# Two-layer sign convolution: conv1 and adds by PSUM bank, means read from PSUM, means matmul ahead of the next conv0

### Which function is being tuned?

```python
x = x + depthwise_conv3x3(sign(group_norm(x)), sign(kernel0))    # layer 0
x = x + depthwise_conv3x3(sign(group_norm(x)), sign(kernel1))    # layer 1
# group_norm: 32 groups of 8 channels; mean and variance over height, width and the 8 channels
# sign(v) = 1 where v >= 0, else -1; padding SAME with zeros
```

### What does the change do?

Conv1, the adds and the waits of conv0 on the adds go by four parts of two channels (a bank) in place of two halves of four channels. The means of layer 1 are read by the sign operations straight from PSUM, from the last bank's spare columns; the copy to SBUF holds only the two columns for layer 0, and VectorE doesn't wait for it. TensorE brings the means of pair p+1 right behind conv1 of pair p, ahead of all of conv0 of pair p+2.

```diff
+MEANS_CHANNEL = GROUP - BANK_CHANNELS
+PARTS = tuple(range(c, c + BANK_CHANNELS) for c in range(0, GROUP, BANK_CHANNELS))
...
         def means1_and_carried(p):
-            return slots[0:H, p % SLOTS, 0, MEAN1_AT:MEANS0_AT + PAIR]
+            return slots[0:H, p % SLOTS, MEANS_CHANNEL, MEAN1_AT:MEANS0_AT + PAIR]
...
         def minus_mean1(i):
-            return means[:, i // PAIR % SLOTS, i % PAIR:i % PAIR + 1]
+            at = MEAN1_AT + i % PAIR
+            return slots[0:H, i // PAIR % SLOTS, MEANS_CHANNEL, at:at + 1]
...
             def take_means(p):
                 dve.wait_ge(means_ready, p + 1)
                 if p + SLOTS < PAIRS:
-                    nc.vector.tensor_copy(means[:, p % SLOTS, :], means1_and_carried(p)).then_inc(means_taken, 1)
-                else:
-                    nc.vector.tensor_copy(means[:, p % SLOTS, 0:PAIR], means1(p)).then_inc(means_taken, 1)
+                    nc.vector.tensor_copy(means[:, p % SLOTS, :], carried(p)).then_inc(means_taken, 1)
...
-            def add(p, half):
-                dve.wait_ge(conv1_ready, HALVES * p + half + 1)
-                channels = channels_of(half)
+            def add(p, part):
+                dve.wait_ge(conv1_ready, len(PARTS) * p + part + 1)
+                channels = slice(PARTS[part].start, PARTS[part].stop)
...
                 take_means(p)
-                dve.wait_ge(means_taken, p + 1)
                 for half in range(HALVES):
                     bit1(p, half)
+                kept = len(PARTS) // HALVES
                 if p == PAIRS - 1:
-                    add(p - 1, HALVES - 1)
-                for half in range(HALVES - 1 if p == PAIRS - 2 else HALVES):
-                    add(p, half)
+                    for part in range(len(PARTS) - kept, len(PARTS)):
+                        add(p - 1, part)
+                for part in range(len(PARTS) - kept if p == PAIRS - 2 else len(PARTS)):
+                    add(p, part)
...
-            def conv(layer, p, half, channels=None):
+            def conv(layer, p, part):
                 g = p // GROUP_PAIRS
-                channels = channels or range(half * HALF, (half + 1) * HALF)
+                channels = PARTS[part]
                 if layer == 1:
-                    pe.wait_ge(sign1_ready, (HALVES * p + half + 1) * PAIR)
+                    if channels.start % HALF == 0:
+                        pe.wait_ge(sign1_ready, (HALVES * p + channels.start // HALF + 1) * PAIR)
...
-                    pe.wait_ge(sign0_ready, (p - SLOTS + 1) * PAIR)
-                    pe.wait_ge(added, HALVES * (p - SLOTS) + half + 1)
+                    if part == 0:
+                        pe.wait_ge(sign0_ready, (p - SLOTS + 1) * PAIR)
+                    pe.wait_ge(added, len(PARTS) * (p - SLOTS) + part + 1)
...
             for p in range(PAIRS):
-                conv(1, p, 0)
-                conv(1, p, 1)
-                if p + SLOTS < PAIRS:
-                    conv(0, p + SLOTS, 0, range(0, BANK_CHANNELS))
+                for part in range(len(PARTS)):
+                    conv(1, p, part)
                 if p + 1 < PAIRS:
                     bring_means(p + 1)
                 if p == PAIRS - 2:
-                    pe.wait_ge(added, HALVES * p + 1)
+                    pe.wait_ge(added, len(PARTS) * p + 1)
                     keep_warm(p % SLOTS, LAST_WARM_UP)
                 if p + SLOTS < PAIRS:
-                    conv(0, p + SLOTS, 0, range(BANK_CHANNELS, HALF))
-                    conv(0, p + SLOTS, 1)
+                    for part in range(len(PARTS)):
+                        conv(0, p + SLOTS, part)
```

More of the change, by code:

```diff
@@ L98, in sign_conv_kernel @@
         pair_sums = sb("pair_sums", [H, SUMS, 2 * PAIR], F32)
-        means = sb("means", [H, SLOTS, 2 * PAIR], F32)
+        means = sb("means", [H, SLOTS, PAIR], F32)
         conv_sums = sb("conv_sums", [H, SUMS, PAIR], F32)
@@ L159, in means1_and_carried, with carried @@
         def means1_and_carried(p):
-            return slots[0:H, p % SLOTS, 0, MEAN1_AT:MEANS0_AT + PAIR]
+            return slots[0:H, p % SLOTS, MEANS_CHANNEL, MEAN1_AT:MEANS0_AT + PAIR]
         def means1(p):
-            return slots[0:H, p % SLOTS, 0, MEAN1_AT:MEANS0_AT]
+            return slots[0:H, p % SLOTS, MEANS_CHANNEL, MEAN1_AT:MEANS0_AT]
+        def carried(p):
+            return slots[0:H, p % SLOTS, MEANS_CHANNEL, MEANS0_AT:MEANS0_AT + PAIR]
         def minus_mean1(i):
-            return means[:, i // PAIR % SLOTS, i % PAIR:i % PAIR + 1]
+            at = MEAN1_AT + i % PAIR
+            return slots[0:H, i // PAIR % SLOTS, MEANS_CHANNEL, at:at + 1]
         def own_mean0(i):
@@ L172, in minus_mean0 @@
         def minus_mean0(i):
-            at = PAIR + i % PAIR
+            at = i % PAIR
             return means[:, i // PAIR % SLOTS, at:at + 1]
@@ L245, in _ @@
                     for half in range(HALVES):
-                        sp.wait_ge(added, HALVES * p + half + 1)
+                        sp.wait_ge(added, len(PARTS) * p + len(PARTS) // HALVES * (half + 1))
                         store(p, channels_of(half))
                 else:
-                    sp.wait_ge(added, HALVES * (p + 1))
+                    sp.wait_ge(added, len(PARTS) * (p + 1))
                     store(p, slice(0, GROUP))
@@ L258, in _ @@
                     if g >= BAND_RING:
-                        sp.wait_ge(conv1_ready, HALVES * GROUP_PAIRS * (g - 1))
+                        sp.wait_ge(conv1_ready, len(PARTS) * GROUP_PAIRS * (g - 1))
                     load_bands(sp, g, 0, REGION - 1, bands_loaded[g])
@@ L415, in take_means @@
                 if p + SLOTS < PAIRS:
-                    nc.vector.tensor_copy(means[:, p % SLOTS, :], means1_and_carried(p)).then_inc(means_taken, 1)
-                else:
-                    nc.vector.tensor_copy(means[:, p % SLOTS, 0:PAIR], means1(p)).then_inc(means_taken, 1)
+                    nc.vector.tensor_copy(means[:, p % SLOTS, :], carried(p)).then_inc(means_taken, 1)
             def bit1(p, half):
                 if p >= RING:
-                    dve.wait_ge(conv1_ready, HALVES * (p - RING + 1))
+                    dve.wait_ge(conv1_ready, len(PARTS) * (p - RING + 1))
                 channels = channels_of(half)
@@ L485, in bring_means @@
                                  start=False, stop=True, skip_group_check=True).then_inc(means_ready, 1)
-            def conv(layer, p, half, channels=None):
+            def conv(layer, p, part):
                 g = p // GROUP_PAIRS
-                channels = channels or range(half * HALF, (half + 1) * HALF)
+                channels = PARTS[part]
                 if layer == 1:
-                    pe.wait_ge(sign1_ready, (HALVES * p + half + 1) * PAIR)
+                    if channels.start % HALF == 0:
+                        pe.wait_ge(sign1_ready, (HALVES * p + channels.start // HALF + 1) * PAIR)
                 elif p < SLOTS:
-                    pe.wait_ge(first_sign0_ready, (p + 1) * PAIR)
-                else:
-                    pe.wait_ge(sign0_ready, (p - SLOTS + 1) * PAIR)
-                    pe.wait_ge(added, HALVES * (p - SLOTS) + half + 1)
-                if p == 0 and half == 0:
+                    if part == 0:
+                        pe.wait_ge(first_sign0_ready, (p + 1) * PAIR)
+                else:
+                    if part == 0:
+                        pe.wait_ge(sign0_ready, (p - SLOTS + 1) * PAIR)
+                    pe.wait_ge(added, len(PARTS) * (p - SLOTS) + part + 1)
+                if p == 0 and part == 0:
                     pe.wait_ge(constants_set, CONSTANTS)
@@ L501, in conv @@
                         pe.wait_ge(layer1_loaded, H // COPIES * DMA)
-                if layer == 0 and p % GROUP_PAIRS == 0 and half == 0:
+                if layer == 0 and p % GROUP_PAIRS == 0 and part == 0:
                     pe.wait_ge(bands_loaded[g], (H // COPIES + LAYERS) * DMA)
@@ L523, in _ @@
             warm_up(WARM_UP[2])
-            conv(0, 0, 0)
-            conv(0, 0, 1)
+            for part in range(len(PARTS)):
+                conv(0, 0, part)
             bring_own_mean0(2)
@@ L528, in _ @@
             warm_up(WARM_UP[3])
-            conv(0, 1, 0)
-            conv(0, 1, 1)
+            for part in range(len(PARTS)):
+                conv(0, 1, part)
             keep_warm(1, WARM_UP[4])
```

### What did one profiled run look like?

How to read it: one execution, slowest core, us unless ns; L and a number is a source line. 1 busy time by engine, 2 the same in 40 slices (tenths; PEclk the granted TensorE clock), 3 DMA queues, 4 the chain that set the end, 5 groups by cost and what they waited for, 6 DMA issues and landing times.

```text
span 204.7 us, 5374 instructions; the slowest of 8 cores (201.1 to 204.7 us)
## 1 busy us (share of the span) xinstructions
PE 182.6 (89%) x1672; PEld 154.8 (76%) x1672; DVE 159.3 (78%) x252; ACT 153.1 (75%) x288; POOL 96.6 (47%) x136
## 2 busy tenths in 40 slices
PE   6999489999999998999999989999999999999960
PEld 2457378788888887788888878888888888888840
DVE  5322258799888888888888889988888888888791
ACT  2253499988888988888888888888899888555300
POOL 3500145555555555555555555555555555555000
PEclk9999969999999999999999999999999999999996
DMA  4948999999999999998999999999999954444536
GB/s 68 276 104 215 297 294 317 313 292 324 274 327 322 314 315 314 310 319 264 258 344 369 347 318 298 305 328 268 330 335 316 328 208 160 160 157 157 162 108 206
DMA packets 9749, 54.87 MB, mean 268 GB/s; under 512 B 1630, under 2 KB 1630, under 8 KB 9722
## 3 DMA queue, kind: packets, MB, share of 16 engines
q1 hardware_dynamic: 9458, 54.23, 84.9%
q10 hardware_dynamic: 264, 0.31, 0.8%
HBM read 28.19 MB, written 26.31 MB: 266 GB/s over the span
## 4 chain that ended last, share of the span: by engine, by line
PE 53%; DVE 19%; issue 9%; DMA 8%; ACT 3%; SPq 2%; DVEq 1%; ACTq 0%; POOL 0%; POOLq 0%
PE slots L507 52%; DVE pairs L435 15%; DMA pairs<-x 5%; DMA taps<-k 3%; DVE signs L426 2%; PE slots L484 2%; SPq L203 1%; ACT unread L326 1%; ACT unread L338 1%; SPq L209 1%; DVEq L87 1%; ACT compared L347 1%; DVE rows L194 0%; DVEq L431 0%; DVE sum_rows L396 0%
## 5 line engine op out<-in xcount | busy, mean ns | idle before, releaser
L507 PE MATMUL slots<-signs,bands 113*128 113x224 bf16 x1536 | 165.2, 260 | 12.9 <-DVE signs L426 5.0
L507 PEld LDWEIGHTS slots<-signs,bands 113*128 113x128 fp8e4 x1536 | 142.7, 99 | 31.7 <-issue 28.0
L426 DVE SCALAR_TENSOR_TENSOR signs<-slots,means,pairs 112x448 bf16<-112x448 f32 x128 | 78.8, 680 | 5.8 <-DVE means L416 4.9
L435 DVE TENSOR_TENSOR pairs<-pairs,slots 112x896 f32<-112x896 f32 x64 | 69.4, 1087 | 17.3 <-PE slots L507 14.6
L338 ACT ACTIVATE unread<-slots 112x896 bf16<-112x896 f32 x64 | 58.0, 912 | 19.1 <-PE slots L507 19.1
L326 ACT ACTIVATE unread<-pairs 112x896 bf16<-112x896 f32 x64 | 60.1, 946 | 11.3 <-DMA pairs<-x 9.5
L305 POOL TENSOR_SCALAR steep<-pairs,means 112x896 bf16<-112x896 f32 x30 | 30.3, 1011 | 53.9 <-DVE means L416 53.9
L347 ACT ACTIVATE compared<-pairs,means 112x896 bf16<-112x896 f32 x30 | 31.2, 1041 | 7.7 <-DVE means L416 6.6
L286 POOL TENSOR_SCALAR signs<-steep 112x896 bf16<-112x896 bf16 x30 | 28.4, 948 | 4.6 <-POOL steep L305 4.6
L286 POOL TENSOR_SCALAR signs<-compared 112x896 bf16<-112x896 bf16 x30 | 28.5, 951 | 2.5 <-ACT compared L347 2.5
L294 POOL TENSOR_TENSOR pair_sums<-pair_sums,conv_sums 112x2 f32<-112x2 f32 x32 | 6.2, 195 | 31.9 <-ACT unread L338 31.9
(11 more groups left out here) (25 smaller groups left out, 13.1 us busy)
## 6 DMA issues: line engine op xcount, KB each, us to landing
pairs<-x SPq DMA_DIRECT2D x32, 784.0 KB, 9.5
out<-pairs SPq DMA_DIRECT2D x30, 784.0 KB, 6.8
bands<-band_rows SPq DMA_DIRECT2D x12, 148.7 KB
out<-pairs SPq DMA_DIRECT2D x4, 392.0 KB, 3.2
band_rows<-rows SPq DMA_DIRECT2D x4, 152.2 KB
bands<-band_rows ACTq DMA_DIRECT2D x4, 74.6 KB
bands<-band_rows SPq DMA_DIRECT2D x4, 74.2 KB
bands<-sum_rows SPq DMA_DIRECT2D x8, 2.6 KB
```

Source lines behind the costliest of these rows:

```text
L426: nc.vector.scalar_tensor_tensor(sign_of(1, i, channels), slot_of(i)[:, channels, :], minus_mean1(i), item(i)[:, channels, :], ALU.subtrac ...
L435: nc.vector.tensor_tensor(where, where, taken, ALU.subtract).then_inc(added, 1)
L507: last = nc.tensor.matmul(slots[:, p % SLOTS, c, 0:PAIR * W], bands[:, g % BAND_RING, at:at + M], signs[layer][:, p % RING, c, :, dx:dx + ...
```

### What were the times without the change?

| | |
|---|---|
| time, median of 3 runs (lowest, highest) | 206.28 us (205.82, 206.85) |
| profiled execution: its own time | 206.22 us |
| profiled execution: span of the slowest core | 204.7 us |
| span of the other cores | 201.1 to 204.0 us |
| granted TensorE clock of the slowest core | 0.982 |
| TensorE matmul busy | 182.6 us (89%) |
| VectorE busy | 159.3 us (78%) |
| ScalarE busy | 153.1 us (75%) |
| GpSimd busy | 96.6 us (47%) |
| DMA | 54.87 MB, 268 GB/s over the span |

### What did the forecast say?

TensorE and VectorE were taken to bound the kernel together, in a ring; 5.20 us per pair against 5.37 saves 0.17 us times about 29 pairs, 5 us, from 206.3 to 201.3. Predicted 201.5 us, range 198 to 206.5.

### What happened to the run time?

The edit cost 1.4% of the run time.

| | before | after |
|---|---|---|
| time, median (lowest, highest) of 9 runs each | 206.84 us (205.82, 208.51) | 209.24 us (207.84, 210.35) |
| span of the slowest core in the profiled execution | 204.7 us | 207.3 us |
| VectorE busy | 159.3 us | 165.4 us |
| ScalarE busy | 153.1 us | 150.6 us |

The kernel became slower by 1.4% (ratio 1.0136, 95% interval 1.0101 to 1.0171), about 2.8 us.

What follows compares the result with a forecast made beforehand.

Steps and rivals of the forecast that it cites:

- should hardly wait: TensorE's means matmul, 6 matmuls earlier: the total it needs ended at 101.79 us, conv1 just before 102.04, so hardly any wait.
- The old ring of TensorE and VectorE: Conv1, adds and conv0: TensorE and VectorE wait for each other, 5.37 us per pair; the change opens this.
- the first add, which was to wait for nothing: VectorE's first add: a quarter of conv1, 0.74 us, is done during the second half of the signs, saving a 0.39 us idle.
- Four adds of a quarter in place of two of a half: VectorE's adds: 0.62 us for each quarter, thus 2.48 us per pair for 2.27.
- VectorE's pair: VectorE without idle: 2.46 + 2.48 + 0.16 for the copy + 0.1 of issue = 5.20 us, against 5.37.
- TensorE's, put at some 5.1: TensorE's need per pair, some 5.1 us, less than VectorE's 5.20.
- The way to the other side: VectorE: quarter adds 0.7 us apart, signs 0.03 us longer each; 5.6 us per pair, 212 us; slower by over 0.5%: 0.14.
- I expect DMA to absorb the faster pace: DMA, at some 310 GB/s while loads run, has loads pairs ahead and was expected to absorb the faster pace.
- 5 us of gain: Whole kernel: 0.17 us times about 29 pairs, from 206.3 to 201.3 us.

### Why was the prediction wrong?

The change takes 1.4% more time because TensorE's means matmul now stands ahead of all of the next conv0 (the layer 0 convolution of a pair, 24 matmuls). That closes a ring: conv0 (2.40 us), ScalarE's two sums of it (1.92), GpSimd's total (0.20), the means matmul (0.33) and three hand-overs (0.64 together) follow each other, 5.49 us per pair, longer than the 5.37 us that a pair took before. The order alone, put into the kernel before, gave the same 5.49 us and 208.3 us (ratio 1.0096, 1.0058 to 1.0133). The order put back in the changed kernel gave 4.84 us per pair where nothing waited for DMA, and a ratio of 0.9807 (0.9726 to 0.9888). With each conv0 sum reading half the channels and the order left, pairs took 4.77 us.

Step by step:

- **The step that failed: the means matmul, brought six matmuls earlier, "should hardly wait".** I compared the end of GpSimd's total, 101.79 us, with the end of conv1, just before 102.04. But 0.25 us is what the hand-over from GpSimd to TensorE takes alone (185.46 to 185.71 in the trace after), so the slack was nothing, and the change was to shorten what stood on the other side. Worse, a slack between two moments of one pair isn't the test. A turn from one means matmul to the next has to be summed. In the order of before, 18 of conv0's 24 matmuls are in it, and the trace before has its two ends:

```profile
102.62 0.27 PE L484 MATMUL slots<-pair_sums,averager 112*112 112x4 f32 x2
...
106.97 0.20 POOL L294 TENSOR_TENSOR pair_sums<-pair_sums,conv_sums 112x2 f32<-112x2 f32 x1 [0.55 <-ACT unread L338]
```

With the total's own 0.20 us and the hand-over of 0.25 that is 4.80 us, under the 5.37 of the pace. With six matmuls more in it (some 0.6 us) it is over. In the profiled run TensorE waited 14.9 us for the total.
- **The old ring of TensorE and VectorE opens: right in part.** TensorE's waits for the adds and VectorE's for its copy of the means, 4.9 us each, went. But the first add, which was to wait for nothing, still waited 0.38 us in nearly every pair (14.0 us in all), as conv1 now ran late behind the held conv0; with the order put back these waits were 4.2 us. Conv1 and adds by banks of two channels alone brought the pair to 5.06 us and the kernel to a ratio of 0.9837 (0.9761 to 0.9912); means read from PSUM alone brought 5.16 us and 0.9865 (0.9801 to 0.9930). So two of the three parts of the change are gains.
- **Four adds of a quarter in place of two of a half cost VectorE 0.2 us per pair: mis-sized.** With the order put back, four that wait for nothing take 2.28 us in a row; two old ones took 2.27. One lasts 0.62 us, but the next starts after 0.555. VectorE's pair was then 4.86 us, not 5.20, and TensorE's, put at some 5.1, was 4.84 without a pause. The Trainium skill, VectorE: DVE Perf Modes, section "The TRN2 errata — SBUF-src ops pay a fixed extra latency per instruction", gives (N+151)/0.96 ns for a float32 add of two tensors; at 448 that makes an estimate of 624 ns, and the trace has 621, which agrees. It is a duration, and a sum of durations would be 2.5 us where the row of four took 2.28.
- **The way to the other side was the wrong one.** I named slow quarter adds and a slow PSUM operand as what could make the kernel slower. The operand cost 0.02 us in four sign operations (2.48 for 2.46), the adds 0.01 us.
- **"I expect DMA to absorb the faster pace": wrong too, but hidden behind the first.** With the order put back, pairs of 4.84 us should have given 16 us and gave 4. From 30 to 150 us, while loads and stores run together, the slowest core moved 308 to 318 GB/s in every kernel run, whatever its pace; the mean of the eight cores rose from 312 to 320. The bands (the matmul weights of the next group of channels) came late and stopped TensorE for 8.2 us, and behind two of the stops the granted clock fell to about 0.8, which cost 3.1 us more. When the bands were loaded one pair sooner, the time stayed (ratio 0.9809 for 0.9807), with ScalarE waiting 17.1 us for image pairs in place of 10.6. The quicker pace counted mainly where the loads end: the slowest cores reached the total of the 25th of the 32 pairs at 156.0 us before and 155.6 with the order put back, and from there to the end of the span they took 48.7 and 45.7 us. For 5.20 us per pair I had counted 5 us of gain; the kernels with one part of the change and 5.16 or 5.06 us per pair gained 2.8 and 3.4 us (1.35% of 206.8 and 1.63% of 206.5). The HBM Reference of the Trainium skill, section "Specifications (TRN2)", puts a core's share at about 358 GB/s. The stretches from 30 to 150 us stay 11% or more below it on the slowest cores and 8% or more on any core (329 at most), though single slices of 5 us go up to 375.

Left open: the 0.4% between the order alone and the whole change, whose intervals overlap, and whether the 308 to 318 GB/s are the memory's ceiling for such mixed traffic, which no kernel with less traffic tested.

### What carries over to other kernels?

Before an instruction is moved forward on an in-order engine, write down the ring that it closes (what it waits for, what waits behind it, and back to itself one tile later) and sum it with its hand-overs; it must be shorter than the pace that you hope for, not than the present one. Work that stands between a long reduction's input and the small matmul that needs its result is cover, not delay. And where loads and stores already keep the DMA engines busy (a share of 0.99 to 1.01 from 30 to 150 us here, before the change too), a faster compute pace may pay mainly in the stretch after the last load.

### What did the runs show of the hardware that was not expected?

An instruction that waits for what has long been done still costs about 0.06 us on a path with no slack. In the first group of the kernel after, where sums and totals don't yet wait for a free place in the ring of eight, the totals start 5.37 us apart; later, with one more wait ahead of a ScalarE sum and one ahead of the GpSimd total, 5.49. The chain in the first group:

```profile
56.06 0.02 issue
...
56.20 0.07 ACT unread L345
...
58.12 0.02 issue
...
58.26 0.20 POOL pair_sums L301
```

From conv0's end to ScalarE's start 0.14 us, from ScalarE's end to the total's start 0.14; in a later turn (conv0's end at 182.95, ScalarE's start at 183.14 and end at 185.06, the total at 185.26) the same stretches took 0.19 and 0.20, and the whole turn 0.12 more. The added wait of ScalarE, in that later turn:

```profile
183.03 0.02 ACTq L341
183.04 0.04 issue
```

The order alone, put into the kernel before, shows the same two paces, 5.37 us in the first group and 5.49 later. So the turn without these two waits is as long as a pair before the change, and the 0.12 us that each pair lost is about their price.
